# A gated cross-attention block in another instruction order, with its layer norms on ScalarE

## What was changed

VectorE's passes that normalize the queries and the result (`x_normed`, `x_normed2`) become ScalarE activations with a scale and a bias, for which GpSimd makes two more small tiles. In each slot the values of a chunk are multiplied one slot later (`values_of(g, c, s - 1)` with s from 1). A slot's maxima stand apart, one after each half of the projection and so on, not at its end. VectorE does `residual`, which empties `p_out`, ahead of more of its other work. `stage_maxima` stands a slot ahead of the transposes that read it, and the router's last transposes go to the next block's first slot. In the prologue the values of the context are made between the maxima, copied by ScalarE and scaled by batch; the first block's maxima get four banks; the output weights' low halves move into the first block; W_kv lies in another buffer. The core of the diff:

```diff
-        QUERIES_AT, STATS_AT, NORM_AT = (6, 7, 8, 9), (0, 1), (3, 4)
+        STATS_AT, NORM_AT, QUERIES_AT = (0, 1), (3, 4, 5, 6), (7, 8, 9, 10)
         OUT_AT, RESIDUAL_AT = 2, (3, 5, 7, 9)
-        MAXIMA_T_AT, NORMED_AT, ROUTER_AT, ROUTER_T_AT = 12, (13, 14), (16, 17), 19
-        BASE_AT = (14, 16, 17, 18)
-        LATE = [1] * 11 + [2] + [0] * 8
-        EARLY = [0] * 13 + [2, 3, 3, 3, 3, 2, 3]
+        STAGE_AT, MAXIMA_T_AT = 11, 12
+        NORM2_AT, NORMED_AT, ROUTER_AT = (12, 12, 13, 14), (13, 13, 14, 15), (17, 18)
+        BASE_AT = (11, 12, 16, 17)
+        LATE = [1] * 9 + [2, 2] + [0] * 9
+        EARLY = [0] * 12 + [2, 2, 2, 3, 3, 2, 2, 3]
...
+        def query_bank(g, t):
+
+            return ptr if g > 1 else (first_queries_T, second_queries_T)[g][t % 2]
+
+        def maxima_bank(g, n):
+
+            return first_maxima[n % 4] if g == 0 else pb[:, n % 2]
...
@@ -391,8 +408,11 @@
 
                 pool.wait_ge(mv_ready, g + 1)
                 order.mark(pool.tensor_tensor(ve[:, ln, :], mv[:, ln, :, 1], eps[:, :], ALU.add))
-                order.settled()
-                pool.tensor_tensor(rstd[:, ln, :], ve[:, ln, :], neghalf[:, :], ALU.pow).then_inc(rstd_ready, 1)
+                order.mark(pool.tensor_tensor(nm[:, ln, :], mv[:, ln, :, 0], minus[:, :], ALU.mult))
+                order.settled()
+                order.mark(pool.tensor_tensor(rstd[:, ln, :], ve[:, ln, :], neghalf[:, :], ALU.pow))
+                order.settled()
+                pool.tensor_tensor(nb[:, ln, :], nm[:, ln, :], rstd[:, ln, :], ALU.mult).then_inc(rstd_ready, 1)
 
             def residual_base(g, t):
 
...
+            def norm_queries(g, t):
+
+                act.wait_ge(rstd1_ready, g + 1)
+                at_least(act, q_full, (g - 1) * TT + t + 1)
+                act.activation(xn[:, t, :], xin[:, t, :], ACT.Identity, scale=rstd[:, 0, t:t + 1],
+                               bias=nb[:, 0, t:t + 1]).then_inc(xn_ready, 1)
+
+            def norm_result(g, t):
+
+                act.wait_ge(rstd2_ready, g + 1)
+                at_least(act, s_xn2st, 16 * g)
+                at_least(act, x_full, (g - 1) * TT + t + 1)
+                act.activation(xn2[:, t, :], xr[:, g % 2, t, :], ACT.Identity, scale=rstd[:, 1, t:t + 1],
+                               bias=nb[:, 1, t:t + 1]).then_inc(xn2_ready, 1)
...
             for g in range(BLKS + 1):
                 for i in range(SLOTS_OF_BLOCK):
+                    c, s = divmod(i, NL)
                     if exists(g) and exists(tile_of(g, i)[0]):
                         weights(*tile_of(g, i))
-                    if i % NL == 0 and i > 0 and exists(g):
-                        values_high(g, i // NL - 1)
-                    if i == 0 and exists(g - 1):
+                    if g == 0 and i == 2:
+                        act.wait_ge(s_wo, 16)
+                        act.activation(woh[:, :, :], wo_raw[:, :, :], ACT.Copy, scale=scl[:, 2, 0:1]).then_inc(wo_hi_done, 1)
+                    if g == 0 and i == 5:
+                        context_values_high(1)
+                    if i == 1 and exists(g - 1):
                         values_high(g - 1, DC - 1)
+                    if s == 1 and c > 0 and exists(g):
+                        values_high(g, c - 1)
+                    if i in NORM_AT and exists(g + 2):
+                        norm_queries(g + 2, NORM_AT.index(i))
                     if i in QUERIES_AT and exists(g + 2):
                         queries_high(g + 2, QUERIES_AT.index(i))
                     if i == MAXIMA_T_AT and exists(g + 1):
                         maxima(g + 1)
-                    if i in NORMED_AT and exists(g - 1):
-                        for t in range(2):
-                            normed(g - 1, 2 * NORMED_AT.index(i) + t)
-                    if i == ROUTER_AT[-1] + 1 and exists(g - 1):
+                    for t in range(TT):
+                        if i == NORM2_AT[t] and exists(g - 1):
+                            norm_result(g - 1, t)
+                    for t in range(TT):
+                        if i == NORMED_AT[t] and exists(g - 1):
+                            normed(g - 1, t)
+                    if i == ROUTER_AT[-1] and exists(g - 1):
...
-            def norm_result(g, t):
-
-                dve.wait_ge(rstd2_ready, g + 1)
-                at_least(dve, s_xn2st, 16 * g)
-                at_least(dve, x_free, g * TT)
-                dve.tensor_scalar(xn2[:, t, :], xr[:, g % 2, t, :], mv[:, 1, t, 0:1], rstd[:, 1, t:t + 1],
-                                  ALU.subtract, ALU.mult).then_inc(xn2_ready, 1)
...
-            for g in range(BLKS + 1):
+            gate_scale(0)
+            for g in range(BLKS + 2):
                 for i in range(SLOTS_OF_BLOCK):
                     c, s = divmod(i, NL)
-                    if i == 0 and exists(g - 2):
-                        router(g - 2)
-                    if s == 2 and exists(g):
+                    maxima_of = iter(maxima_at(g, i))
+
+                    def maxima(count):
+                        for block_of, n in islice(maxima_of, count):
+                            maximum(block_of, n)
+
+                    if i == 0 and exists(g - 1):
+                        values(g - 1, DC - 1, 1)
+                    if s == 0 and c > 0 and exists(g):
+                        values(g, c - 1, 1)
+                    if s == 3 and exists(g):
                         values(g, c, 0)
-                    if s == 4 and exists(g):
-                        values(g, c, 1)
-                    if i == MAXIMA_T_AT and exists(g + 1):
-                        stage_maxima(g + 1)
-                    if i in (MAXIMA_T_AT, MAXIMA_T_AT + 1) and exists(g - 1):
-                        for t in range(2):
-                            norm_result(g - 1, 2 * (i - MAXIMA_T_AT) + t)
-                    for block_of, n in maxima_at(g, i):
-                        maximum(block_of, n)
-                    if i == 0 and exists(g - 1):
+                    maxima(1)
+                    if i in RESIDUAL_AT and exists(g - 1):
+                        residual(g - 1, RESIDUAL_AT.index(i))
+                    maxima(1)
+                    if i == 1 and exists(g - 1):
                         values_low(g - 1, DC - 1)
-                    if s == 0 and i > 0 and exists(g):
+                    if s == 1 and c > 0 and exists(g):
                         values_low(g, c - 1)
                     if i in QUERIES_AT and exists(g + 2):
                         queries_low(g + 2, QUERIES_AT.index(i))
-                    if i in RESIDUAL_AT and exists(g - 1):
-                        residual(g - 1, RESIDUAL_AT.index(i))
+                    if i == 0 and exists(g - 2):
+                        router(g - 2)
+                    maxima(1)
+                    if i == STAGE_AT and exists(g + 1):
+                        stage_maxima(g + 1)
                     if i - 1 in RESIDUAL_AT and exists(g - 1):
                         result_stats(g - 1, RESIDUAL_AT.index(i - 1))
                         if i - 1 == RESIDUAL_AT[-1]:
...
-            def project(g, t, half):
-
-                if half == 0:
+            def project(g, t, c):
+
+                if c == 0:
                     at_least(pe, w_free, g * TT + t)
                     if t == 0:
                         at_least(pe, r_rows, g)
                     if t == 0 and g == 0:
+                        pe.wait_ge(scl_ready, 3)
                         pe.wait_ge(wo_hi_done, 1)
                         pe.wait_ge(wol_ready, DC)
                 tok = slice(t * P, (t + 1) * P)
-                for c in range(2 * half, 2 * half + 2):
-                    if t == 0:
-                        pe.wait_ge(v_free, g * DC + c + 1)
-                    pe.matmul(pw[:, :], vh[:, g % 2, c, tok], woh[:, c, :], start=c == 0, stop=False)
-                    pe.matmul(pw[:, :], vh[:, g % 2, c, tok], wol[:, c, :], start=False, stop=False)
-                    done = pe.matmul(pw[:, :], vl[:, g % 2, c, tok], woh[:, c, :], start=False, stop=c == DC - 1)
-                if half == 1:
+                if t == 0:
+                    pe.wait_ge(v_free, g * DC + c + 1)
+                pe.matmul(pw[:, :], vh[:, g % 2, c, tok], woh[:, c, :], start=c == 0, stop=False)
+                pe.matmul(pw[:, :], vh[:, g % 2, c, tok], wol[:, c, :], start=False, stop=False)
+                done = pe.matmul(pw[:, :], vl[:, g % 2, c, tok], woh[:, c, :], start=False, stop=c == DC - 1)
+                if c == DC - 1:
                     done.then_inc(w_full, 1)
 
             def normed(g, t):
...
-            for g in range(BLKS + 1):
+            pe.wait_ge(b_free, BU)
+            early = iter(range(EARLY_MAXIMA))
+            for s in range(NL):
+                logits_of(0, 0, s)
+                if s < DC:
+                    if s == 0:
+                        pe.wait_ge(scl_ready, 2)
+                    context_values_of(1, 1, s)
```

(211 more changed lines are left out.)

122 lines of the change are left out of this document (65 added, 57 removed).

## The computation

```python
x = x + tanh(g_xattn[0]) * xattn(layernorm(x), ctx, W_kv, b_kv, W_o, b_o)
x = x + tanh(g_ffn[0]) * experts(layernorm(x), router_w, router_b, w1, b1, w2, b2)

def xattn(q, c, W_kv, b_kv, W_o, b_o):          # 16 heads of 32; q is not projected
    k, v = split(heads(c @ W_kv + b_kv), 2)
    attn = softmax(einsum('bhqd,bhkd->bhqk', heads(q), k) / sqrt(32))
    return merge(einsum('bhqk,bhkd->bhqd', attn, v)) @ W_o + b_o

def experts(x, ...):                            # 8 experts, each takes its 1024 best tokens
    G, idx = top_k(softmax(x @ router_w + router_b).T, 1024)
    h1 = relu(x[idx] @ w1 + b1)
    return scatter_add(idx, (h1 @ w2 + b2) * G)
```

## Baseline

| | before |
|---|---|
| median of three runs | 2096.89 us |
| the profiled execution: its time, its span | 2094.58 us, 2092.8 us |
| TensorE matmuls busy (share of the span) | 1872.6 us (89%) |
| VectorE, GpSimd, ScalarE busy | 39%, 35%, 31% |
| ScalarE, exp of one 128x512 tile, mean (x160) | 686 ns |
| VectorE, maximum over 128x308, mean (x256) | 474 ns |
| GpSimd, low half of the probabilities, 128x512, mean (x160) | 1167 ns |

### Profiler output for the unedited kernel

How to read it: one execution, slowest core, us unless ns; L and a number is a source line. 1 busy time by engine, 2 the same in 40 slices (tenths; PEclk the granted TensorE clock), 3 DMA queues, 4 the chain that set the end, 5 groups by cost and what they waited for, 6 DMA issues and landing times.

```text
span 2092.8 us, 28026 instructions
## 1 busy us (share of the span) xinstructions
PE 1872.6 (89%) x10237; PEld 1428.1 (68%) x10238; DVE 823.9 (39%) x1593; ACT 646.8 (31%) x972; POOL 734.5 (35%) x518
## 2 busy tenths in 40 slices
PE   7677777777627999999999999999999999999997
PEld 4244444444316888888888888888888888888885
DVE  4876666653473422332332232233233223322222
ACT  1365555555202233123213312321331232233111
POOL 2165554455315245224405412430450342144011
PEclk9579898888857999999999999999999999999998
DMA  4323322222113233223303412330340333133011
GB/s 145 92 72 112 112 91 78 76 82 72 62 40 106 81 84 101 63 41 101 102 6 96 112 41 51 107 90 10 107 110 21 71 101 76 31 101 91 6 21 21
DMA packets 142425, 156.06 MB, mean 75 GB/s; under 512 B 16555, under 2 KB 94763, under 8 KB 142303
## 3 DMA queue, kind: packets, MB, share of 16 engines
q1 hardware_dynamic: 127966, 120.71, 18.7%
q0 software_dynamic: 14336, 33.56, 8.2%
HBM read 106.89 MB, written 33.55 MB: 67 GB/s over the span
## 4 chain that ended last, share of the span: by engine, by line
PE 69%; DVE 2%; POOL 1%; issue 0%; DMA 0%; ACT 0%; DVEq 0%; POOLq 0%
PE p_results L1624 11%; PE p_hidden L1611 11%; PE p_hidden L1613 11%; PE p_hidden L1612 11%; PE p_results L1626 11%; PE p_results L1625 11%; PE p_tokens_T L1599 1%; PE p_counts L1560 1%; PE p_counts L1579 0%; PE p_counts L1599 0%; DVE carried L1379 0%; DVE gathered L1374 0%; POOL out_rows L1224 0%; DVE gathered L1387 0%; DVE onehot_p L1457 0%
## 5 line engine op out<-in xcount | busy, mean ns | idle before, releaser
L1485 DVE CAST hidden_hi<-hidden 128x512 fp32r<-128x512 f32 x256 | 127.9, 500 | 987.7 <-ACT hidden L1289 987.7
L1289 ACT ACTIVATE hidden<-p_hidden,b_T 128x512 f32<-128x512 f32 x256 | 176.3, 689 | 1041.8 <-PE p_hidden L1613 1041.8
L1208 POOL TENSOR_TENSOR weights_lo<-weights_raw,weights_hi 128x1024 fp32r<-128x1024 f32 x128 | 308.3, 2412 | 334.5 <-ACT weights_hi L1284 333.9
L1624 PE MATMUL p_results<-weights_hi,hidden_hi 128*128 128x512 f32 x1024 | 405.6, 396 | 0.0
L1611 PE MATMUL p_hidden<-tokens_hi,weights_hi 128*128 128x512 f32 x1024 | 399.5, 390 | 1.5 <-DVE tokens_lo L1492 1.5
L1613 PE MATMUL p_hidden<-tokens_hi,weights_lo 128*128 128x512 f32 x1024 | 399.3, 390 | 0.0
L1626 PE MATMUL p_results<-weights_hi,hidden_lo 128*128 128x512 f32 x1024 | 399.3, 390 | 0.0
L1612 PE MATMUL p_hidden<-tokens_lo,weights_hi 128*128 128x512 f32 x1024 | 399.1, 390 | 0.0
L1625 PE MATMUL p_results<-weights_lo,hidden_hi 128*128 128x512 f32 x1024 | 399.0, 390 | 0.0
L1224 POOL DMA_INDIRECT out_rows<-results,index_scatter x64 | 100.3, 1567 | 493.0 <-ACT results L1301 477.3
L407 POOL TENSOR_TENSOR probs<-exps,probs 128x512 f16<-128x512 f32 x160 | 186.2, 1167 | 225.4 <-ACT probs L450 224.9
(11 more groups left out here) (253 smaller groups left out, 1971.6 us busy)
## 6 DMA issues: line engine op xcount, KB each, us to landing
weights_raw<-in_w SPq DMA_DIRECT2D x256, 256.0 KB, 2.9
x_in<-in_x SPq DMA_DIRECT2D x8, 1024.0 KB, 5.3
x_rows<-in_x SPq DMA_DIRECT2D x8, 1024.0 KB, 5.5
q_stack<-q_hi SPq DMA_DIRECT2D x64, 128.0 KB, 2.9
out_rows<-x_rows SPq DMA_DIRECT2D x8, 1024.0 KB, 4.3
normed_rows<-x_normed SPq DMA_DIRECT2D x8, 1024.0 KB, 4.5
q_stack<-q_lo SPq DMA_DIRECT2D x32, 128.0 KB, 3.1
probs<-in_wkv SPq DMA_DIRECT2D x4, 512.0 KB, 5.4
```

Source lines behind the costliest of these rows:

```text
L1208: pool.tensor_tensor(wl[:, c, :], raw[:, c % RING, :], wh[:, c, :].bitcast(F32), ALU.subtract).then_inc(w_lo, 1)
L1289: act.activation(hf[:, s % 2, :], p1[:, s % 2, :], ACT.Relu, bias=b1t[:, bass.ds(e * FC + s % FC, 1)]).then_inc(relu_done, 1)
L1485: order.mark(dve.tensor_copy(hh[:, s % 2, :], hf[:, s % 2, :]))
L1624: pe.matmul(py[:, t, :], hh[:, s % 2, tok], wh[:, c, D:2 * D], start=c == 0, stop=False)
```

## Expected

It took the attention blocks as bound by TensorE's queue and its waits, no engine being full. Waits 59, minus 15 new waits, plus clock 12, plus prologue 12 gave 68 us saved: 2029 us, range 1990 to 2075.

## On the chip

The edit saved 3.4% of the run time.

The changed kernel takes 2025.05 us (median of four runs, 2023.55 to 2025.24); the kernel before took 2096.51 us beside it. The ratio is 0.9659, 95% interval 0.9642 to 0.9676: 71.5 us, or 3.4%, less. The profiled execution's span is 2023.2 us.

What follows compares the result with a forecast made beforehand.

Steps and rivals of the forecast that it cites:

- the projection's bank: Attention blocks: TensorE's 33.8 us wait for the projection's bank to be emptied; early residual meets less VectorE queue, 20 us saved.
- TensorE's waits are the path: Attention, 110 to 530 us: no engine full; blocks bound by TensorE's queue and its waits, four of them making 94 us.
- The four waits: Attention blocks: TensorE's waits for projection's bank, low probabilities, staged maxima and maxima banks, 94 us; 59 us of them saved.
- the wait for the probabilities: Attention blocks: values a slot later give GpSimd about 2.6 us more; 24 of 27.8 us of wait gone.
- the staged maxima: Attention blocks: TensorE's wait for maxima not yet staged; staging a slot earlier saves 10 of 18.6 us.
- the maxima's banks: Attention blocks: TensorE's wait for the maxima banks; making maxima singly saves 5 of 13.5 us.
- New waits and ScalarE's eight passes: Attention blocks: eight more ScalarE passes, about 5.5 us per block, 39 in all; each precedes an exp, 15 us lost.
- The danger it named: Attention: ScalarE's norms wait for GpSimd's longer chain and hold exps, stalling logits and values; 2125 us; slower overall 0.09.
- Two terms that it put at nothing: Attention: TensorE's waits for the transposes' bank and for the router's last transposes; the prediction counted no time for either.
- The clock: Attention stretch: granted clock 0.87, between levels of 1.2 and 2.4 GHz; fewer gaps speed the matmuls, 12 us saved.
- The prologue: Prologue: VectorE busy 74 of 110 us; copies, norms and output weights leave it, 12 us saved.

## Afterwards

### Why the prediction was right, and which terms were mis-sized

**The main cause.** The prediction was 2029 us, faster, and 2025.05 us was measured. Most of the gain came from two hand-overs inside the attention's slots that were too tight for the engine on the other side: GpSimd's low probabilities, for which the values' matmuls wait, and VectorE's residual, which empties the projection's bank. With the values' matmuls one slot later as the only change (the queries' transposes a slot later with them), the kernel before went from 2095.70 to 2066.87 us; with VectorE's residual moved ahead of its maxima besides, to 2036.27 us, 58.2 of the 71.5 us that the whole change brings. Undone alone in the changed kernel, the values' slot costs 30.3 us (2055.38 us), about what it gave alone (28.8 us).

**TensorE's waits are the path.** The prediction read the blocks as bound by TensorE and by what it waits for, with no engine full. That was right: from the first block's router logits to the last exp TensorE's idle time fell from 81.2 to 44.9 us with the same matmuls, while ScalarE's work grew from 180 to 202 us without harm to the sum.

**The four waits.** For 110 to 530 us the prediction counted 24 us off the wait for the probabilities, 20 off the projection's bank, 10 off the staged maxima and 5 off the maxima's banks, 59 in all. Over the same work in the changed kernel, 107 to 460 us, they fell by 24.6 (27.8 to 3.2), 23.9 (33.8 to 9.9), 10.8 (18.6 to 7.8) and 3.5 us (13.5 to 10.0), 62.8 in all: each about as counted. The reason given for the projection was too narrow. In the old order, with the values already later, moving VectorE's residual ahead was worth 58.2 - 28.8 = 29.4 us; put back alone in the changed kernel it cost 13.6 us (2038.65 us) and returned 6.4 us of the wait (8.4 to 14.8, from the first block's router logits to the last exp). In the new order other pieces shorten the same wait: with the norms back on VectorE the projection waited 13.8 us there instead of 8.4. The moves overlap, so the costs of undoing each can't be added up. Spreading the maxima was sized by its own small wait; put back at the slot's end they cost 16.1 us (2041.12 us).

**New waits and ScalarE's eight passes.** The prediction took 15 us back, because each of ScalarE's new norms stands in front of an exp. In 107 to 460 us TensorE waits 6.4 + 4.6 + 3.6 + 2.4 = 17.0 us for ScalarE's norms and its copies of the transposed result; before, the result's norms had cost it 2.7 us. So 14.3 us is the measured size, as counted. The danger it named, that norms waiting for GpSimd's longer chain hold the exps, showed at 4.9 us of ScalarE's idle time between the first block's router logits and the last exp. (Its 2125 us for that case is not written out: 39 us on top of 2096.9 would be 2136.) With the norms back on VectorE the kernel took 2034.09 us: the move is worth 9.0 us net.

**Two terms that it put at nothing.** The transposes' bank, which VectorE empties by its low halves of queries and values, costs TensorE 12.7 us in 107 to 460 us, against 2.3 before. Most of it doesn't come from the norms: with the values (and the queries' transposes, which must follow) a slot later as the only change, TensorE already waited 8.3 us for VectorE's low halves of the queries between the first block's router logits and the last exp, where it had not waited for them before; with the norms back on VectorE 5.9 us stayed, as in the changed kernel. On the other side, a wait of 5.3 us of the router's last transposes is gone in the changed kernel, where they stand a block later; no run put them back.

**The clock: the term that was too small.** It counted 12 us. Over the same work TensorE's matmuls took 314.3 us before and 289.1 after, 25.2 us less, at a granted clock of 0.87 and 0.94 between the levels of 1.2 and 2.4 GHz; time multiplied by clock is 273.5 and 271.7 us, so nearly all of the difference is the clock's. The projection's matmuls show both levels before (379 and 634 ns) and only the upper one after (377 to 379 ns). Idle time is thus paid twice: with the values back in their old slot TensorE idled 10.5 us more (55.4 against 44.9) and its matmuls took 11.7 us more. The page "TensorE: Matmul & The Clock Gate" of the Trainium skill (section "A second HAM failure mode: psum-queue depth-cycling") says that frequent short idles between groups of matmuls make the clock swing between its two levels; the trace of the kernel before agrees, with waits of at most 3.2 us in that stretch and a clock of 0.87. No fixed price shows: the residual put back added 3.9 us of idle time and 7.1 us to the matmuls, while moving it ahead in the old order took off 17.0 and 2.8 us.

**The prologue: the step that had the path wrong.** The prediction counted 12 us there, because copies, norms and the output weights leave VectorE. VectorE did lose 12 us of work (62.0 instead of 74.2 us), but the point with the same work still to come was reached only 3 us earlier (107 instead of 110 us): VectorE's work alone was not the path. The first exp began 4.1 us earlier (82.6 against 86.7 us), but the sixth at 96.0 against 95.9. In the changed kernel TensorE waits 4.1 and 3.6 us in the prologue for the banks that the query transposes share with VectorE's low halves. And nearly all of the 10.6 us by which the first block's router logits came earlier (192.2 against 202.8 us) is had with the old prologue too: with the values' slot and the residual moved alone they came at 193.2 us. No run undid the prologue alone.

So the sum, 59 - 15 + 12 + 12 = 68 us, came near the measured 71.5 us partly by luck. The four waits and ScalarE's were sized rightly; the clock gave 25 us and not 12, the prologue 3 and not 12, and of the two terms left out one cost 10 us and the other gave 5. These errors offset one another.

### What to carry to other kernels

When no engine is full, list what the bottleneck queue waits for and ask of each wait whether its producer has a whole slot of slack; one slot more for a hand-over that missed by up to 2.3 us was worth 29 us here, half of it by the clock, and no arithmetic changed. In the queue of the engine that frees a bank, put the pass that frees it ahead of work that nobody waits for yet. Where TensorE's granted clock moves between the levels, count idle time dearer than its length, but not at a fixed price: between the kernels compared here a us of idle time went with 0.2 to 2.2 us on the matmuls, and with 0.6 over the whole change. And don't add up what single moves are worth when they shorten the same wait.

### What was not expected of the hardware

VectorE's passes between tiles in SBUF (the on-chip memory that holds the tiles) are not of one length. The small subtraction that stages the maxima (128x64) and the norm of the result (128x512), shortest, median, longest in ns, before:

```profile
L577 DVE TENSOR_TENSOR max_staged<-max_logit,max_staged x8: 224/1108/1121, 75.5 to 474.7; 128x64 f16<-128x64 f32 x8
L618 DVE TENSOR_SCALAR x_normed<-x_rows,mean_var,rstd x32: 532/536/1496, 182.6 to 561.4; 128x512 f32<-128x512 f32 x32
```

and the same norm back on VectorE in the changed kernel:

```profile
L622 DVE TENSOR_SCALAR x_normed<-x_rows,mean_var,rstd x32: 541/1318/1466, 171.1 to 501.1; 128x512 f32<-128x512 f32 x32
```

The timeline before shows what goes on beside it:

```profile
240.37 2.26 POOL L407 TENSOR_TENSOR probs<-exps,probs 128x512 f16<-128x512 f32 x2
240.49 1.11 DVE L577 TENSOR_TENSOR max_staged<-max_logit,max_staged 128x64 f16<-128x64 f32 x1
```

The subtraction begins 0.12 us after the first of two GpSimd passes of about 1.15 us and ends with that pass, five times its length alone. The page "SBUF — State Buffer" of the Trainium skill (section "SBUF: two separate sides") says that VectorE, in passes with two SBUF inputs (beside a GpSimd pass that reads SBUF) or in its two-port modes, and GpSimd share a pair of ports that one of them holds for a whole instruction; these rows agree. Rows of the changed kernel don't: six of its eight subtractions took 0.22 us within a small GpSimd pass of 1.01 us that had begun first and reads SBUF too, as in these:

```profile
269.31 1.01 POOL L413 TENSOR_TENSOR rstd<-var_eps,neg_half 128x4 f32<-128x4 f32 x1
270.05 0.22 DVE L629 TENSOR_TENSOR max_staged<-max_logit,max_staged 128x64 f16<-128x64 f32 x1
```

So the length of the GpSimd pass alone doesn't tell. The norms show the same split in the kernel before: of the 32 norms of the result the 22 that began while no GpSimd pass ran took 0.53 to 0.55 us, the 10 that began within one of 128x512 took 1.37 to 1.50 us. Back on VectorE in the changed order, 28 of the 32 began within such a pass and the median was 1.32 us (0.80 us for the norms of the queries), against 0.80 to 0.84 us on ScalarE; this is probably part of why moving them paid. The hold itself was not tried apart by a run.
